# First attention: two units scored from two halves of the rows, with unread products behind four pairs

### What is the reference?

```python
def _L0_attn_ref(x, Wqkv, bqkv, Wout, bout, gamma, beta):
    ...
    q = (jax.nn.elu(q) + 1.0 + FEAT_EPS) / jnp.sqrt(jnp.asarray(E, q.dtype))
    k = jax.nn.elu(k) + 1.0 + FEAT_EPS
    kv = jnp.einsum('blhe,blhf->blhef', k, v)
    kv_cumsum = jnp.cumsum(kv, axis=1)
    k_cumsum = jnp.cumsum(k, axis=1)
    num = jnp.einsum('blhe,blhef->blhf', q, kv_cumsum)
    den = jnp.einsum('blhe,blhe->blh', q, k_cumsum)[..., None] + FEAT_EPS
    out = (num / den).reshape(B, L, D)
    out = out @ Wout.T + bout
    ...
x = x + _L0_attn_ref(_layernorm(x, axis=-1), ...)
x = x + _L0_xattn_ref(_layernorm(x, axis=-1), ctx_1024, ctx_1024)
```

### What does the change do?

The padded queries cover 4 heads instead of 8: `of_head` is now one in rows 16a to 16a+15 and again in rows 64+16a to 64+16a+15, so that one padded tile of 128 rows serves two units. `scores` handles a pair of units: each unit takes 64 rows of keys and of padded queries, in two products of 256 columns, and the two units' products alternate. A pair is issued every second step. Behind the pairs 1 to 4, `keep_busy` adds two products of 512 columns each, written to a bank that nothing reads before it is written again. GpSimd's wait for the padded queries is adapted.

```diff
--- before.py
+++ after.py
@@ -113,6 +113,12 @@
     e.matmul(out, w_hi, x_hi, start=first, stop=False)
     e.matmul(out, w_hi, x_lo, start=False, stop=False)
     return e.matmul(out, w_lo, x_hi, start=False, stop=last)
+
+
+def keep_busy(pe, bank, w, x, n):
+
+    for _ in range(n):
+        pe.matmul(bank, w, x, start=True, stop=True)
 
 
 def res_tile(k, b):
@@ -197,9 +203,12 @@
 
     nc, dram = k.nc, k.dram
     NT = P // H0E
+    NR = P // 2
+    HT = NT // 2
     NU = NG * NB
     WEIGH_LAG, TURN_LAG, VALUES_LAG = 3, 2, 4
     END = 2 * NU + NG + VALUES_LAG
+    BUSY_PAIRS, BUSY = (1, 2, 3, 4), 2
 
     HEADS, O_TURN, PROJ, Y_STATS, Y_NORM, X_STATS, X_NORM, X_TURN = 6, 7, 9, 10, 11, 12, 13, 14
     HEADS_2 = NU + NG - 1 + VALUES_LAG + 1
@@ -214,8 +223,8 @@
     wo_t = sb("wo_t", [P, KD, D])
     b_qkv = sb("b_qkv", [P, 6])
     bv_bc, bo_bc, gamma_bc, beta_bc = (sb(n, [P, D]) for n in ("bv_bc", "bo_bc", "gamma_bc", "beta_bc"))
-    of_head = sb("of_head", [P, NT])
-    eps_of_head = sb("eps_of_head", [P, NT])
+    of_head = sb("of_head", [P, HT])
+    eps_of_head = sb("eps_of_head", [P, HT])
     mask = sb("mask", [P, P])
     ln = Norm(k, sb, sem, "ln")
     ln_y = Norm(k, sb, sem, "ln_y", group=1)
@@ -226,7 +235,7 @@
     x_lo = sb("x_lo", [P, KD, CT], F32R)
     ee = sb("ee", [P, 2, CT])
     rr = sb("rr", [P, 4, CT])
-    qm = sb("qm", [P, KD, NT, CT])
+    qm = sb("qm", [P, KD, HT, CT])
     kt = sb("kt", [P, KD, CT])
     v1 = sb("v1", [P, NB, H0, H0E + 1])
     den = sb("den", [P, NB, H0])
@@ -332,7 +341,7 @@
         for b in range(NB):
             pool.tensor_tensor(v2[:, b, :, 0:H0E], heads(cx[:, b, :]), one[:].unsqueeze(2).broadcast_to([P, H0, H0E]),
                                ALU.mult).then_inc(v2_done, 1)
-        pool.wait_ge(qm_done[0], NG)
+        pool.wait_ge(qm_done[0], KD)
         for a in range(NT):
             pool.memset(km[:, :, a, :], 0.0).then_inc(km_zeroed, 1)
         for i in range(END + 1):
@@ -368,10 +377,10 @@
             act.activation(ee[:, j % 2, :], ring[j][:], ACT.Exp, bias=b_qkv[:, n:n + 1]).then_inc(er_done, 1)
             act.activation(rr[:, n, :], ring[j][:], ACT.Relu, bias=b_qkv[:, n:n + 1]).then_inc(er_done, 1)
         act.wait_ge(head_step, 3)
-        for g in range(NG):
-            act.wait_ge(f_done, 2 * (g // 2) + 1)
-            for a in range(4 * (g % 2), 4 * (g % 2) + 4):
-                last = act.activation(qm[:, g // 2, a, pair(1)], rr[:, g // 2, pair(1)], ACT.Identity,
+        for c in range(KD):
+            act.wait_ge(f_done, 2 * c + 1)
+            for a in range(HT):
+                last = act.activation(qm[:, c, a, pair(1)], rr[:, c, pair(1)], ACT.Identity,
                                       scale=of_head[:, a:a + 1], bias=eps_of_head[:, a:a + 1])
             last.then_inc(qm_done[1], 1)
 
@@ -422,7 +431,7 @@
         dve.wait_ge(whi_done, 2)
         weights_low(2, lambda w: w[:, :, WV])
         dve.wait_ge(ident_done, 1)
-        dve.tensor_reduce(of_head[:], k.ident[:].rearrange("p (a c) -> p a c", c=H0E), AX.X, ALU.add).then_inc(head_step, 1)
+        dve.tensor_reduce(of_head[:], k.ident[:].rearrange("p (r a c) -> p a r c", r=2, c=H0E), AX.XY, ALU.add).then_inc(head_step, 1)
         dve.wait_ge(head_step, 1)
         dve.tensor_scalar(of_head[:], of_head[:], float(H0E) ** -0.5, None, ALU.mult).then_inc(head_step, 1)
         dve.wait_ge(head_step, 2)
@@ -443,11 +452,10 @@
             feature(2 * c + 1)
             dve.wait_ge(f_done, 2 * c + 2)
             dve.tensor_scalar(kt[:, c, :], rr[:, KD + c, :], FEAT_EPS, None, ALU.add).then_inc(kt_done, 1)
-            for g in (2 * c, 2 * c + 1):
-                for a in range(4 * (g % 2), 4 * (g % 2) + 4):
-                    last = dve.tensor_scalar(qm[:, c, a, pair(0)], rr[:, c, pair(0)], FEAT_EPS, of_head[:, a:a + 1],
-                                             ALU.add, ALU.mult)
-                last.then_inc(qm_done[0], 1)
+            for a in range(HT):
+                last = dve.tensor_scalar(qm[:, c, a, pair(0)], rr[:, c, pair(0)], FEAT_EPS, of_head[:, a:a + 1],
+                                         ALU.add, ALU.mult)
+            last.then_inc(qm_done[0], 1)
             if c == 0:
                 dve.wait_ge(ones_set, 3)
                 dve.wait_ge(small_loaded, SMALL)
@@ -553,15 +561,23 @@
                                   w_hi[:, c, WV], w_lo[:, c, WV], c == 0, c == KD - 1)
             last.then_inc(v_done, 1)
 
-        def scores(u):
-            b, g = u // NG, u % NG
-            pe.wait_ge(kt_done, g // 2 + 1)
-            pe.wait_ge(qm_done[b // 2], g + 1)
-            if u - 3 > 0:
-                pe.wait_ge(wt_done, u - 3)
-            pe.wait_ge(er_done, 2 * min(u + 1, 4))
-            pe.matmul(units[u % 4], kt[:, g // 2, batch(b)], qm[:, g // 2, four(g), batch(b)],
-                      start=True, stop=True).then_inc(sc_done, 1)
+        def scores(n):
+            b, c = n // KD, n % KD
+            pe.wait_ge(kt_done, c + 1)
+            pe.wait_ge(qm_done[b // 2], c + 1)
+            if n > 1:
+                pe.wait_ge(wt_done, 2 * n - 2)
+            pe.wait_ge(er_done, 2 * min(2 * n + 2, 4))
+            for h in (slice(0, 2), slice(2, 4)):
+                for i in range(2):
+                    rows = slice(i * NR, (i + 1) * NR)
+                    last = pe.matmul(units[(2 * n + i) % 4][:, h, :], kt[rows, c, batch(b)], qm[rows, c, h, batch(b)],
+                                     start=True, stop=True)
+                    if h.start > 0:
+                        last.then_inc(sc_done, 1)
+            if n in BUSY_PAIRS:
+                pe.wait_ge(v1_done, NB)
+                keep_busy(pe, m[1][:], w_hi[:, 0, 0:P], w_hi[:, 0, 0:CT], BUSY)
 
         def weigh(u):
             b, g = u // NG, u % NG
@@ -627,9 +643,9 @@
             last.then_inc(proj_done, 1)
 
         for i in range(2 * NU + VALUES_LAG):
-            if i < NU:
-                scores(i)
-            elif i < 2 * NU:
+            if i < NU and i % 2 == 0:
+                scores(i // 2)
+            if NU <= i < 2 * NU:
                 scores_second(i - NU)
             if 0 <= i - WEIGH_LAG < NU:
                 weigh(i - WEIGH_LAG)
```

### Where does the old version spend its time?

How to read it: one execution, slowest core, us unless ns; L and a number is a source line. 1 busy time by engine, 2 the same in 40 slices (tenths; PEclk the granted TensorE clock), 3 DMA queues, 4 the chain that set the end, 5 groups by cost and what they waited for, 6 DMA issues and landing times.

```text
span 464.7 us, 7095 instructions; the slowest of 8 cores (451.1 to 464.7 us)
## 1 busy us (share of the span) xinstructions
PE 409.7 (88%) x2536; PEld 348.3 (75%) x2536; DVE 307.8 (66%) x651; ACT 240.4 (52%) x433; POOL 110.8 (24%) x132
## 2 busy tenths in 40 slices
PE   2999999996987899999997768999899799999664
PEld 1757777786777899999997646778898577998332
DVE  5682586552872988786562356587877879756593
ACT  3660047751562887886683233653534563554271
POOL 5360122200370232345543423010302200000000
PEclk9975899985997999999999777999999899999897
DMA  7990000003167599976865215000105100000001
GB/s 165 303 277 9 0 2 1 0 2 90 58 219 202 149 303 275 269 257 223 276 221 136 69 34 181 2 0 1 46 1 204 68 0 2 1 1 1 0 0 47
DMA packets 23158, 47.60 MB, mean 102 GB/s; under 512 B 4426, under 2 KB 14292, under 8 KB 22356
## 3 DMA queue, kind: packets, MB, share of 16 engines
q1 hardware_dynamic: 21396, 40.32, 29.4%
q0 software_dynamic: 1728, 6.83, 4.5%
HBM read 39.80 MB, written 7.34 MB: 101 GB/s over the span
## 4 chain that ended last, share of the span: by engine, by line
PE 47%; DVE 14%; issue 7%; ACT 3%; DMA 3%; POOL 2%; POOLq 0%; DVEq 0%; ACTq 0%
PE c_p L113 5%; PE c_p L115 5%; PE c_p L114 5%; PE e_sc L2151 2%; PE d_pj L113 2%; PE c_pw L113 2%; PE c_pw L115 2%; PE c_pw L114 2%; PE d_pj L114 2%; PE d_pj L115 2%; PE e_po L2180 2%; PE e_pj L113 2%; PE e_pj L114 1%; PE e_pj L115 1%; DMA ca_raw<-in_moe_w,c_weight_row 1%
## 5 line engine op out<-in xcount | busy, mean ns | idle before, releaser
L1056 POOL TENSOR_TENSOR ct_tg_lo<-c_g,ct_tg_hi 128x512 fp32r<-128x512 f32 x22 | 31.6, 1435 | 67.0 <-ACT ct_tg_hi L1090 67.0
L939 DVE TENSOR_TENSOR c_w_lo<-ca_raw,c_w_hi 128x1024 fp32r<-128x1024 f32 x27 | 34.8, 1295 | 4.3 <-ACT c_w_hi L933 4.1
L1210 DVE SCALAR_TENSOR_TENSOR c_g<-c_p,ca_b,c_s 128x256 f32<-128x256 f32 x36 | 15.7, 476 | 21.9 <-ACT c_s L1082 21.9
L573 PEld LDWEIGHTS ab_po<-ab_v,ab_wt 128*128 128x128 f32 x128 | 21.0, 234 | 11.4 <-issue 10.1
L113 PE MATMUL c_p<-c_t_hi,ca_w_hi 128*128 128x256 f32 x96 | 28.3, 294 | 1.5 <-issue 1.5
L933 ACT ACTIVATE c_w_hi<-ca_raw 128x1024 fp32r<-128x1024 f32 x27 | 28.4, 1061 | 1.5 <-DMA ca_raw<-in_moe_w,c_weight_row 1.2
L113 PE MATMUL c_pw<-c_w_hi,ct_tg_hi 128*128 128x256 f32 x88 | 25.2, 286 | 2.8 <-POOL ct_tg_lo L1056 2.8
L114 PE MATMUL c_p<-c_t_lo,ca_w_hi 128*128 128x256 f32 x96 | 27.6, 287 | 0.0
L115 PE MATMUL c_p<-c_t_hi,ca_w_lo 128*128 128x256 f32 x96 | 27.6, 287 | 0.0
L1082 ACT ACTIVATE c_s<-c_p,ca_b 128x256 f32<-128x256 f32 x36 | 15.1, 475 | 20.7 <-PE c_p L115 19.6
L114 PE MATMUL c_pw<-c_w_lo,ct_tg_hi 128*128 128x256 f32 x88 | 24.8, 282 | 0.0
(11 more groups left out here) (424 smaller groups left out, 1319.8 us busy)
## 6 DMA issues: line engine op xcount, KB each, us to landing
ca_raw<-in_moe_w SPq DMA_DIRECT2D x32, 512.0 KB, 6.3
ca_raw<-in_attn_w SPq DMA_DIRECT2D x8, 512.0 KB, 7.6
moe_rows<-ca_xn SPq DMA_DIRECT2D x1, 2816.0 KB, 20.0
ca_xn<-moe_rows SPq DMA_DIRECT2D x11, 256.0 KB
moe_outs<-c_yrow SPq DMA_DIRECT2D x11, 256.0 KB, 6.1
es_wall<-in_L_xattn_Wkv SPq DMA_DIRECT2D x1, 1024.0 KB, 6.3
fw_w_raw<-in_L_ffn_w_gate SPq DMA_DIRECT2D x1, 1024.0 KB, 5.2
fw_w_raw<-in_L_ffn_w_up SPq DMA_DIRECT2D x1, 1024.0 KB, 8.8
```

What stands on the lines that cost most here:

```text
L573: last = pe.matmul(po_heads[b % 2][:, h, 0:H0E + 1], wt[:, b % 2, h, :], v1[:, b, h, :], start=True, stop=True)
L939: dve.tensor_tensor(lo, raw[n % RING], hi.bitcast(F32), ALU.subtract).then_inc(lo_done, 1)
L1056: pool.tensor_tensor(lo, product_of(u), hi.bitcast(F32), ALU.subtract).then_inc(glo_done, 1)
L1210: last = dve.scalar_tensor_tensor(g[u % 2][:, t], p2[u % 2][:, t], bias(u, 1, n), s1[u % 2][:, t], ALU.add, ALU.mult)
```

### How long did it take before?

| | |
|---|---|
| time, median of 3 runs | 461.44 us (459.18 to 464.16) |
| time of the profiled execution | 466.49 us |
| span of its slowest core (core 1) | 464.7 us |
| spans of all 8 cores | 451.1 (core 4) to 464.7 us |
| busy in the span, core 1 | PE 409.7 us (88%), DVE 307.8 (66%), ACT 240.4 (52%), POOL 110.8 (24%) |
| first attention's scores, core 1 | first at 21.6 us, last at 59.4 us |
| second attention's first scores, core 1 | 60.9 us |

### What was expected?

TensorE, busy without a gap from 28 us, sets the pace. Savings of 6.9 and 2 us less 1.8 and 2 us net about 5 us, plus about 3 us of clock: 461.4 - 8 = 453.4 us, range 447.5 to 460.5.

### Did it help?

New time over old: 1.0247, so slower.

The kernel became slower. The changed kernel took 472.55 us (median of 6 executions, 471.14 to 476.63) against 463.65 us for the kernel before beside it (6 executions, 459.18 to 466.79). The ratio is 1.0247, with a 95% interval of 1.0182 to 1.0312; unlike the medians, it leaves out the executions in which one die ran longer than the other at a lower clock. The profiled execution of the changed kernel took 471.14 us.

The account below looks back on a forecast made before the run.

Parts of the forecast that it names:

- about 5 us less work on a core at full clock: First attention: shorter scores and less padding, minus unread products and VectorE's limit, save a net of about 5 us.
- even odds that the unread products hold the clock: Unread products fill the stretch before core 1's fall to half clock; even odds they hold it, about 3 us more.
- a gain that reaches the end: Engines meet at a barrier behind this block and later weights are in memory early, so 8 us should reach the end.
- sparser products bring the half clock to all cores for longer: Slower case: halves run one after another, some 4 us of clock lost, about 466 us; slower by over 1%: 0.08.
- the saving on scores: TensorE's scores: a pair takes 0.86 us in place of 1.72, so 16 units save 6.9 us at full clock.
- two halves running side by side: Scores of two units in separate halves of the rows overlap, 0.86 us a pair; an assumption.
- The unread products cost: Eight unread 512-column products on TensorE, at 0.23 us a step, add 1.8 us.
- The 2 us expected from VectorE's padding: Ahead of the first masks VectorE loses 8 of 16 padding operations, 2.7 us, of which 2 us are counted.
- the 2 us set aside for a TensorE that waits for VectorE: VectorE, at 0.69 us a mask beside the norms, nears TensorE's shorter batch; 2 us are lost.

### Why was the prediction wrong?

The prediction said 453.4 us, in three steps: about 5 us less work on a core at full clock; even odds that the unread products hold the clock, worth 3 us more; and a gain that reaches the end.

**The clock was the step that failed, and it is the main cause of the measured time.** The prediction took the half clock as something the unread products could only shorten. It put the chance of a slower kernel at 0.08, although it described that very case ("sparser products bring the half clock to all cores for longer"). In the changed kernel the scores of two units take 1.07 us in place of 1.81, and what is left between them are mostly products of 17 columns. That stretch is granted the half clock on seven of eight cores, mostly from 44 to between 65 and 73 us, where before the change four cores had it until 49 to 52 us and a fifth was at 0.81 until 38 us. The last product of the second attention's weighing, near the end of the first block, moved from 98.2 to 102.6 us in the mean. Three kernels show that the work taken off TensorE is what costs the clock. With the 64-row scores and no unread products, the kernel took 476.6 us. With the same scores issued twice, so that TensorE worked about as long on them as before the change (1.93 us a pair) and the second time for nothing, it took 464.1 us. With scores from 128 rows, issued in pairs, it took 461.5 us. The kernel before took 464.1 to 465.0 us beside them. Less work at half the clock is more time: at full clock the changed pair saves 0.10 us, and at half clock its scores take 2.01 us and its two weighings 3.44 us, against 1.07 and 1.70 us at full clock.

What starts a fall is less clear. Scoring units in pairs also makes TensorE wait 0.21 us for VectorE before it turns a batch's result. In the changed kernel 9 of 15 such waits at full clock were followed by the half clock within 3 us, and between 28 and 90 us no fall came anywhere else. In the kernel with pairs scored from 128 rows, none of 16 such waits was, and with each 64-row product issued twice, 4 of 16 were. So the wait did not do it alone. That less work would do it without any wait is not shown: no run had the one without the other, and issuing the products twice also took away a wait of 0.50 us for the first mask.

The Trainium skill, page "TensorE: Matmul & The Clock Gate", section "What's actually happening", says that "the default state is throttled, and activity releases the throttle". By that rule a change that takes work away can cost clock, and the traces agree: from 46 to 56 us the changed kernel was at 0.50 on seven of eight cores, and with 64-row scores issued twice six of eight were at 1.00. The page's section "HAM oscillation — how this bites in real kernels" puts the fall down to gaps in which TensorE waits for data. Here the traces agree in part: the falls of the changed kernel came behind waits of 0.21 us, but the same waits brought no fall with pairs of scores from 128 rows, and TensorE then stayed at 0.50 while busy for 4.00 of 4.00 us in every stretch from 36 to 72 us on core 1. Being busy all the time in the profile did not bring the full clock back.

**The even odds for the unread products.** They did help, but ended too early. Behind the pairs 1 to 4, they held the full clock to 42 to 45 us on four cores, and on two more but for 34 to 38 us. On these six cores the long fall began there, where the pairs without unread products follow. Without any, the fall came at 26 to 36 us on all eight cores and the kernel took 476.6 us; with six more of them, behind the later pairs too, it took 464.2 us. The same eight products added to the kernel before left seven of eight cores at full clock from 28 to 90 us in one profile, but its granted clock in the mean of all cores and compared executions, 0.947, was that of the kernel before.

**The work saved.** The prediction put the saving on scores at 6.9 us; for eight pairs of units it was 8 x (1.81 - 1.07) = 5.9 us. The direction was right; that it comes from two halves running side by side was assumed and is not shown, as one unit's products behind the other's took the same 2.01 us a pair at half clock. The Trainium skill, page "TensorE: Matmul & The Clock Gate", section "Part 3: Packing small matmuls — row/col tiling", says that small products can be placed in separate tiles of the array and run concurrently; no run here decides whether that is what happened. The unread products cost 4 x 0.56 = 2.2 us, not 1.8. Two weighings took 0.08 us more behind unread products and 0.19 us more without them (1.81 against 1.62). The 2 us expected from VectorE's padding came in large part: the first mask started 1.5 us earlier in the mean of cores. Of the 2 us set aside for a TensorE that waits for VectorE, two waits of 0.21 us were found on the core that kept the full clock. The net at full clock was put at 5 us. On that core the stretch from the first weighing to the second attention's first scores took 23.7 us, against 24.4 to 24.8 on the three cores that kept the full clock before, about 0.8 us less. With the first weighing 1.4 us earlier in the mean, that is an estimate of about 2 us. This mis-sizing alone would have left the forecast on the faster side, at 461.4 - 5 = 456.4 us.

**The gain reaches the end.** The prediction held that what is gained in the first block is not lost behind it. From the last product of the second attention's weighing to the end of the span it was 359.6 us before and 358.1 us after in the mean of cores, so a difference in the first block did pass on. It passed on with the other sign.

One more thing stays open. Four kernels held the full clock on more cores than the kernel before did in its profile (the kernel before with unread products, pairs with scores from 128 rows, unread products behind every pair but the first, and every score product issued twice), and none of them was faster than 0.9942 of it at the edge of its interval. The kernel before had a mean clock of 0.945 to 0.947 in the executions beside them, above the 0.932 of the profile that the prediction was read from, so it seems to fall less often than that one execution suggests.

### What carries over to other kernels?

Before taking work off TensorE in a stretch made of small products, look at the granted clock of that stretch on all eight cores: where some cores already fall to 0.50, what the clock takes can be more than the work saved. Weigh a product by what it does for the clock as well as by its time, and if filler is needed, run it until the dense work resumes, not for the first half of the stretch: with unread products behind the pairs 1 to 4 the kernel took 472.6 us, behind the pairs 1 to 7 464.2 us, which is no gain over the kernel before. The quickest test of such a suspicion is to issue the shortened products twice: if the kernel gets faster, look whether the granted clock rose with it, and whether a wait went away.

### What did the runs show that was not expected?

- Useless work made the kernel 12.5 us faster: 476.61 us with each 64-row score product issued once, 464.09 us with each issued twice.
- A float32 score pair from 64 rows took 1.07 us at full clock against 1.81 us for the same two units from 128 rows, and 2.01 us at half clock in either order of the halves.
- The same wait of 0.21 us was followed by the half clock 9 times in 15 with the changed kernel's short scores, and 0 times in 16 with pairs of scores from 128 rows.
- A TensorE that the profile counts as 100% busy, for 4.00 of 4.00 us, was held at 0.50 for over 30 us on one core (core 1, 36 to 72 us), while core 2 ran the same program at 1.00 from 28 to 90 us and ended 23.9 us earlier (445.5 against 469.4 us).
